# Graph attention from raw, turned x: scores as rows through DRAM, projection one batch further ahead

**Profile.** The page is one execution under the profiler, slowest core; times in us unless marked ns, Lnnn a source line. Parts: engine busy times, 40 slices in busy tenths (PEclk is TensorE's granted clock), DMA queues, the critical chain, the costliest instruction groups (busy, mean ns, idle before and its releaser), DMA issues. The chain is left out here.

```text
span 703.3 us, 13818 instructions; the slowest of 8 cores (693.0 to 703.3 us)
## 1 busy us (share of the span) xinstructions
PE 617.8 (88%) x3959; PEld 530.4 (75%) x3959; DVE 543.8 (77%) x1561; ACT 460.9 (66%) x944; POOL 408.2 (58%) x574
## 2 busy tenths in 40 slices
PE   3579999999976989999999999999987979987884
PEld 3368998989864778888888888888874567875562
DVE  5338979777757678999999999999964667724896
ACT  1188887878827678888888888888842223405572
POOL 3622554451331378888888998888895452401452
PEclk9989999999976699999999999999995989998898
DMA  7720000000000000000000000000000000000001
GB/s 193 188 73 1 1 1 2 1 1 1 1 1 24 5 9 11 11 11 10 11 12 10 11 12 10 12 11 11 9 1 0 1 0 2 1 0 1 1 1 30
DMA packets 21290, 12.24 MB, mean 17 GB/s; under 512 B 5048, under 2 KB 19360, under 8 KB 21216
## 3 DMA queue, kind: packets, MB, share of 16 engines
q1 hardware_dynamic: 19584, 11.10, 6.3%
q10 hardware_dynamic: 1632, 0.27, 0.2%
HBM read 8.47 MB, written 0.79 MB: 13 GB/s over the span
## 5 line engine op out<-in xcount | busy, mean ns | idle before, releaser
L1235 DVE SCALAR_TENSOR_TENSOR mb_conv<-mb_b_proj,conv_w,mb_conv 128x511 f32<-128x511 f32 (+1 forms) x141 | 104.2, 743 | 7.2 <-ACT mb_conv L1028 4.6
L581 PE MATMUL gat_b_o<-gat_wh,gat_probs_t 128*128 128x128 f32 x512 | 72.1, 285 | 4.8 <-ACT gat_probs_t L669 4.3
L922 PEld LDWEIGHTS mb_b_y<-mb_xdt,mb_seg_exp 128*128 128x128 f32 x512 | 68.8, 195 | 3.6
L1187 POOL TENSOR_TENSOR mb_y_gated<-mb_y,mb_z 128x256 f32<-128x256 f32 x64 | 51.7, 808 | 33.7 <-DVE mb_y L1285 32.7
L581 PEld LDWEIGHTS gat_b_o<-gat_wh,gat_probs_t 128*128 128x128 f32 x512 | 65.4, 200 | 6.2 <-ACT gat_probs_t L669 6.1
L922 PE MATMUL mb_b_y<-mb_xdt,mb_seg_exp 128*128 128x64 f32 x512 | 65.4, 272 | 0.0
L1247 DVE TENSOR_TENSOR mb_seg_exp<-mb_seg_exp,mb_xh 128x512 f32<-128x512 f32 x64 | 56.2, 879 | 5.9 <-ACT mb_seg_exp L1061 5.9
L1168 POOL TENSOR_TENSOR mb_xdt<-mb_xh,dt 128x256 f32<-128x256 f32 x64 | 40.6, 634 | 24.6 <-ACT mb_xh L1073 17.3
L1061 ACT ACTIVATE mb_seg_exp<-mb_b_seg 128x512 f32<-128x512 f32 x64 | 38.3, 598 | 18.4 <-PE mb_b_seg L887 17.5
L1170 POOL TENSOR_TENSOR mb_xd<-mb_xh,d_wide 128x256 f32<-128x256 f32 x64 | 48.0, 751 | 0.0
L654 ACT ACTIVATE gat_leaky<-gat_masked,gat_wh 128x512 f32<-128x512 f32 x64 | 45.5, 716 | 2.1
(11 more groups left out here) (333 smaller groups left out, 1988.4 us busy)
## 6 DMA issues: line engine op xcount, KB each, us to landing
X<-in_x SPq DMA_DIRECT2D x16, 256.0 KB, 6.3
mb_ct<-mb_xbc SPq DMA_DIRECT2D x16, 128.0 KB, 2.2
seg_rows_in<-cum_rows SPq DMA_DIRECT2D x128, 2.0 KB
adj<-in_adj SPq DMA_DIRECT2D x4, 256.0 KB, 4.8
w<-in_L_ffn_W SPq DMA_DIRECT2D x2, 512.0 KB
seg_rows_in<-cum_rows SPq DMA_DIRECT2D x64, 4.0 KB
w<-in_L_ffn_Wo SPq DMA_DIRECT2D x1, 512.0 KB
out<-ex_out SPq DMA_DIRECT2D x2, 256.0 KB, 2.4
```

Of the source, the lines that this page charges most:

```text
L581: mm = pe.matmul(b_o[u][:, t * P:(t + 1) * P], PT[t % 2][:, s, :], WH[b % RING][:, s, 0:128], start=(s == 0), stop=(s == T - 1))
L922: mm = pe.matmul(bank[:, HD * h:HD * h + HD], ES[q % 4][:, h, :], XDT[q % 2][:, HD * h:HD * h + HD], start=True, stop=True)
L1187: pool.tensor_tensor(YG[q % 2][:, 0:INNER], Y[q % 2][:, :], ZS[b % 2][:, c, :], ALU.mult).then_inc(S("y_ready"), 1)
L1235: op = dve.scalar_tensor_tensor(out=dst, in0=bank_of(b, k)[:, 0:N - back], scalar=m.CW[:, g, 3 - back:4 - back], in1=dst, op0=ALU.mult, op ...
```

**Old kernel.**

| what | value |
|---|---|
| time, median of 3 runs | 706.73 us (703.93 to 708.09) |
| the profiled execution: its time / span of its slowest core | 705.0 us / 703.3 us |
| spans of the 8 cores | 693.0 to 703.3 us |
| mean granted TensorE clock by core, share of full speed | 0.938 to 0.956 |
| busy: TensorE, VectorE, ScalarE, GpSimd | 617.8, 543.8, 460.9, 408.2 us |

**Computes.**

```python
def _layernorm(x, axis=-1, eps=1e-05):
    m = jnp.mean(x, axis=axis, keepdims=True)
    v = jnp.var(x, axis=axis, keepdims=True)
    return (x - m) / jnp.sqrt(v + eps)
...
    def _L0_gnn_ref(h, adj_matrix, W, a):
        ...
        Wh = jnp.einsum('bnf,fo->bno', h, W)
        a1, a2 = (a[:Fout, 0], a[Fout:, 0])
        s1 = Wh @ a1
        s2 = Wh @ a2
        e = s1[:, :, None] + s2[:, None, :]
        e = jnp.where(e >= 0, e, ALPHA * e)
        e = jnp.where(adj_matrix[None] == 0, -jnp.inf, e)
        attention = jax.nn.softmax(e, axis=-1)
        h_prime = jnp.einsum('bij,bjo->bio', attention, Wh)
        return h_prime
...
    x = x + _L0_gnn_ref(_layernorm(x, axis=-1), adj, L0_gnn_W, L0_gnn_a)
    x = x + _L0_ffn_ref(_layernorm(x, axis=-1), L0_ffn_W_in, ...)
```

**Change tried.**

- The host passes x twice: with each partition's four tiles side by side, and turned per batch (features on the partitions). The four transposes, the copy of h and the norming on GpSimd are left out.
- The projection uses raw x. The weights have each column's mean taken off, which makes up for the mean of x, and the product is scaled by 1/std when it is copied out of PSUM. The weights have 130 columns: W, W a1, W a2.
- s2 is now column 129 of the product. GpSimd gathers it, a DMA stores it to DRAM (16 bytes from each partition), and a second one loads it to all 128 partitions as a row, which VectorE reads in SBUF with a step of four elements.
- `setup` makes masks, the attention weights and the scale factors alone. L, the mask of edges, the turned output weights, all statistics and the first own power move into `attention`; the other loads are issued between the batches there. Iteration b projects batch b + 4.

```diff
-    for dst, src in later:
-        sp.dma_start(dst, src).then_inc(m.later_loaded, 16)
-    sp.wait_ge(m.later_loaded, 16 * len(later))
+    return later
+
+
+def load_x(sp, m, IN, b):
+    sp.dma_start(m.X[:, b * N:(b + 1) * N], IN["x_rows"][b]).then_inc(m.x_loaded[b // 2], 16)
+
+
+def load_xt(sp, m, IN, b):
+    sp.dma_start(m.XT[b % 4][:, :], IN["x_turned"][b]).then_inc(m.xt_loaded[b % 4], 16)
...
+                load_xt(sp, m, IN, 0)
+                load_x(sp, m, IN, 0)
+                load_x(sp, m, IN, 1)
+                load_xt(sp, m, IN, 1)
                 for t in range(T):
-                    sp.dma_start(ADJ[:, t, :], IN["adj"][t * P:(t + 1) * P, :]).then_inc(S(f"adj_loaded{t}"), 16)
-                sp.dma_start(m.RT[:, :, 0, :], IN["own"].rearrange("(t p) f -> p t f", p=P)).then_inc(S("own_loaded"), 16)
-                def load_x(b):
-                    sp.dma_start(tiles(m.X[:, b * N:(b + 1) * N]),
-                                 IN["x"][b].rearrange("(t p) d -> p t d", p=P)).then_inc(m.x_loaded[b // EACH], 16)
-
-                for b in range(m.FIRST):
-                    load_x(b)
-
-                for dst, src in ((m.WIN[:, :], IN["L0_ffn_W_in"]), (m.DTB[:, :], wide(IN["L0_ffn_dt_bias"], 4)),
-                                 (m.BLIN[:, :], wide(IN["L0_ffn_b_lin"], 128)), (m.AH[:, :], wide(IN["L0_ffn_A_log"], 4))):
-                    sp.dma_start(dst, src).then_inc(S("soon_loaded"), 16)
-                for b in range(m.FIRST, B):
-                    load_x(b)
+                    sp.dma_start(m.NEGM[:, t, :], IN["adj"][t * P:(t + 1) * P, :]).then_inc(m.adj_loaded, 16)
+                load_x(sp, m, IN, 2)
+                load_xt(sp, m, IN, 2)
+                load_x(sp, m, IN, 3)
...
+                pe.wait_ge(S("weights_loaded"), 16 * 2)
+                pe.transpose(b_turn[:, 0:128], W0[:, :], m.IDENT[:, :]).then_inc(S("turned"), 1)
+                pe.wait_ge(S("turned_copied"), 1)
+                pe.matmul(b_small[:, 0:2], WT[:, :], A12[:, :], start=True, stop=True).then_inc(S("small_products"), 1)
+                pe.wait_ge(S("w_raw"), 2)
+                pe.matmul(b_small[:, 256:386], m.ONES[:, :], WRAW[:, :], start=True, stop=True).then_inc(S("w_sums"), 1)
...
+                dve.tensor_copy(WRAW[:, 0:128], W0[:, :]).then_inc(S("w_raw"), 1)
+                dve.wait_ge(S("small_products"), 1)
+                dve.tensor_copy(WRAW[:, 128:130], b_small[:, 0:2]).then_inc(S("w_raw"), 1)
+                dve.wait_ge(S("w_sums"), 1)
+                dve.scalar_tensor_tensor(out=m.WEXT[:, :], in0=b_small[:, 256:386], scalar=-1.0 / P, in1=WRAW[:, :],
+                                         op0=ALU.mult, op1=ALU.add)
...
-        RING = 4
-        H = [mem.sb(f"gat_h{u}", P, T, P) for u in range(2)]
-        HTS = [mem.sb(f"gat_ht{u}", P, N) for u in range(2)]
-        WH = [mem.sb(f"gat_wh{k}", P, T, 129) for k in range(RING)]
+        RING = 5
+        WH = [mem.sb(f"gat_wh{k}", P, T, 130) for k in range(RING)]
+        S2 = [mem.sb(f"gat_s2_rows{k}", P, N) for k in range(3)]
+        S2C = [mem.sb(f"gat_s2_column{u}", P, T) for u in range(2)]
...
-        OWN_HALVES = {b: i for i, b in enumerate((4, 5, 7, 8, 10, 11))}
+        OWN_HALVES = {b: i for i, b in enumerate((1, 2, 4, 5, 7, 8, 10, 11))}
 
         def own_half(i):
-            return i // 2 + 2, i % 2
+            return i // 2 + 1, i % 2
...
-                load_later(sp, m, IN)
+                def s2_rows(b):
+                    sp.wait_ge(S("s2_column"), b + 1)
+                    sp.dma_start(m.s2[b].rearrange("(p t) -> p t", t=T), S2C[b % 2][:, :]).then_inc(S("s2_stored"), 16)
+                    sp.wait_ge(S("s2_stored"), 16 * (b + 1))
+                    wait(sp, S("masked"), (b - 2) * T)
+                    sp.dma_start(S2[b % 3][:, :], wide(m.s2[b], N)).then_inc(S(f"s2_loaded{b % 3}"), 16)
+
+                load_xt(sp, m, IN, 3)
...
+                    if b + 4 < B:
+                        load_x(sp, m, IN, b + 4)
+                        load_xt(sp, m, IN, b + 4)
+                    while b and n < len(later) and n < 3 * b:
+                        dst, src = later[n]
+                        sp.dma_start(dst, src).then_inc(m.later_loaded, 16)
+                        n += 1
+                sp.wait_ge(m.later_loaded, 16 * len(later))
...
-                def norm(b):
-                    wait(pool, S("h_turned"), b - 1)
-                    wait(pool, S("x_rstd"), 2 * (b - m.FIRST + 1))
-                    for t in range(T):
-                        q = b * T + t
-                        pool.tensor_scalar(H[b % 2][:, t, :], m.X[:, q * P:(q + 1) * P], m.NMEAN[:, q:q + 1],
-                                           m.RSTD[:, q:q + 1], ALU.add, ALU.mult).then_inc(S("h_ready"), 1)
...
+                def s2_column(b):
+                    pool.wait_ge(S("wh_ready0"), b + 1)
+                    pool.wait_ge(S("wh_ready1"), b + 1)
+                    wait(pool, S("s2_stored"), 16 * (b - 1))
+                    pool.tensor_copy(S2C[b % 2][:, :], WH[b % RING][:, :, 129]).then_inc(S("s2_column"), 1)
...
-                    dve.tensor_copy(WH[b % RING][:, 0:2, :], b_wh[0][:, 0:260].rearrange("p (t n) -> p t n", t=2)[:, :, 0:129])\
+                    dve.tensor_tensor(WH[b % RING][:, 0:2, :], b_wh[0][:, 0:260].rearrange("p (t n) -> p t n", t=2),
+                                      m.RSTD[:, b * T:b * T + 2].unsqueeze(2).broadcast_to([P, 2, 130]), ALU.mult)\
                        .then_inc(S("wh_ready0"), 1)
...
-                    dve.wait_ge(S("s2_ready"), b + 1)
+                    dve.wait_ge(S(f"s2_loaded{b % 3}"), 16 * (b // 3 + 1))
                     for t in ts:
                         wait(dve, S("leaky_made"), (b - 2) * T + t + 1)
-                        dve.tensor_tensor_reduce(ZM[u][:, t, :], b_s2[:, :], m.NEGM[:, t, :], 1.0, 3 * NEG, ALU.add,
-                                                 ALU.max, TOP[u][:, t:t + 1]).then_inc(S("masked"), 1)
+                        dve.tensor_tensor_reduce(tiles(ZM[u][:, t, :]), S2[b % 3][:, :].rearrange("p (n t) -> p t n", t=T),
+                                                 tiles(m.NEGM[:, t, :]), 1.0, 3 * NEG, ALU.add, ALU.max,
+                                                 TOP[u][:, t:t + 1]).then_inc(S("masked"), 1)
...
+                x_stats(0)
+                x_stats(1)
+                keep_wh(0)
+                for t in range(T):
+                    laplacian(t)
+                keep_wh(1)
+                x_stats(2)
+                keep_wh(2)
+                no_edges()
+                for t in range(T):
+                    diagonal(t)
+                dve.wait_ge(S("mask_known"), 1)
+                x_stats(3)
+                keep_wh(3)
+                mask(0, range(T))
+                tops(0)
+                out_weights()
+                mask(1, range(T))
+                tops(1)
+                x_stats(4)
...
+                    if b + 4 < B:
+                        keep_wh(b + 4)
                     if b + 2 < B:
-                        keep_wh(b + 2)
                         mask(b + 2, range(T))
...
-                def transposes(b):
-                    wait(pe, S("ht_ready"), b)
-                    wait(pe, S("dt_raw"), b - 5)
-                    wait(pe, S("own_copied"), sum(k <= b - 3 for k in OWN_HALVES))
-                    for t in range(T):
-                        pe.wait_ge(S("h_ready"), b * T + t + 1)
-                        mm = pe.transpose(b_turn[:, t * P:(t + 1) * P], H[b % 2][:, t, :], m.IDENT[:, :])
-                    mm.then_inc(S("h_turned"), 1)
-
                 def project(b):
-                    u = b % 2
-                    pe.wait_ge(S("ht_ready"), b + 1)
-                    wait(pe, S("masked"), b * T)
-                    pe.matmul(b_s2[:, :], m.WA2B[:, :], HTS[u][:, :], start=True, stop=True).then_inc(S("s2_ready"), 1)
...
-                for b in range(3):
-                    transposes(b)
-                    project(b)
+                project(0)
+                project(1)
+                pe.wait_ge(m.out_w_loaded, 16 * 3)
+                for g in range(2):
+                    mm = pe.transpose(b_own[:, 128 * g:128 * g + 128], m.WO[:, g, :], m.IDENT[:, :])
+                mm.then_inc(S("wo_turned"), 1)
+                project(2)
+                pe.wait_ge(S("wo_copied"), 1)
+                for g in range(2):
+                    mm = pe.matmul(b_own[:, 256 + 128 * g:384 + 128 * g], WOT[:, 128 * g:128 * g + 128], m.WL[:, :],
+                                   start=True, stop=True)
+                mm.then_inc(S("wf_product"), 1)
+                project(3)
...
                 for b in range(B + 3):
                     if b < B:
                         turn(b, 0)
                         turn(b, 1)
+                    if b + 4 < B:
+                        project(b + 4)
...
-                    if b + 3 < B:
-                        transposes(b + 3)
```

(116 more changed lines are left out.)

119 lines of the change are left out of this document (48 added, 71 removed).

**Forecast.** TensorE was taken to set attention's pace, VectorE then level with it. From 706.7 us, 9 us (13 us over 15 batches, less 4 us moved matmuls) and 7 us at the start come off: about 691 us, range 679 to 705 us.

**After the run.** The edit cost 4.5% of the run time.

The changed kernel takes 736.77 us (median of 4 runs, 734.04 to 737.37), the kernel before 705.33 us beside it: the ratio is 1.0447 (95% interval 1.041 to 1.0483), slower by 31.4 us. The profiled execution has a span of 735.0 us against 703.3 us.

A forecast was written before the change was run, and what follows sets the result against it.

The forecast's parts named there:

- The period of a batch: Steady attention: TensorE work falls from 9.8 to about 8.2 us a batch; with waits the new period is 8.9 us.
- the term for VectorE: Steady attention: VectorE, busy about 8.0 us a batch, then stands level with TensorE.
- TensorE sets the pace, and waits return a part of the gain: Steady attention: TensorE busy 19.6 of each 20 us; waits between TensorE, VectorE and ScalarE lift 8.2 to 8.9 us.
- The way to the other side: Attention's masked add, half as much again: VectorE 1.4 us more a batch, time near 714 us; slower had chance 0.09.
- The start: Start of attention: first masked scores begin at 24 us instead of 31.3 us, taking 7 us off.
- The moved own-row products: First power of the own rows, moved from setup into attention: 32 recorded matmuls at 125 ns, 4 us once.
- Nothing changes behind attention: After attention: no change, so the 9 us and 7 us gains both arrive at the end.

**Why the prediction was wrong.**

The prediction was 691 us, in a range of 679 to 705 us, with 0.82 on faster. Measured were 736.8 us against 705.3 us. The main cause is one operand: the masked add (VectorE adds the row of scores to the mask of missing edges) reads the row in steps of four elements, 16 bytes, and takes 1,092 ns instead of 684 ns, 64 times. With this step alone put back to one element (each score then stands at another neighbour's place), and every transfer as in the change, the add took 686 ns and the kernel 707.2 us: 29.6 of the 31.4 us. Even so it would have missed the range, as the two gains of the forecast, a shorter period and an earlier start, did not come.

- **The period of a batch: forecast 8.9 us, from 9.8 us; measured 13.7 us.** This is the step that failed, and in it the term for VectorE, 8.0 us of work a batch. Measured were 10.3 us. The sum left the masked add at its old price, and the new step costs 4 x 0.41 = 1.6 us a batch. And VectorE had 8.9 us of work in a batch already: the 8.0 us answer to the busy share of fixed windows (79 to 85%) times 9.8 us, and this mean over 60 to 200 us holds the short batches at the end of the stage (5.7, 7.0 and 3.7 us). The steady batches took 9.7 us, and 11.1 us with own-row products (products of the core's own rows with the Laplacian, for a later layer). So 1.6 us less work on TensorE did not bring 8.9 us even without the step: with the add fast again, the step products (for Mamba's step sizes) put ahead of the projection (x times the weights) on TensorE and the masked adds ahead of the weights copy on VectorE, TensorE's work fell to 8.2 us, and the period was 9.8 us.
- **TensorE sets the pace, and waits return a part of the gain: true before, not after.** Before, TensorE was busy 9.45 of 9.73 us. In the changed kernel the pace was set by a ring in which TensorE waits for VectorE's normed x, and VectorE for TensorE's turned probabilities and step products. The transposes and the score product that were taken out stood ahead of the place where TensorE needs the normed x. There it now waits 2.7 us a batch on average (23.5 us in 120 us, 0.4 us before); with the add fast again still 13.1 us in 120 us, 1.2 us a batch, which is most of the 1.6 us that were taken off.
- **The way to the other side was named, its price was not.** The prediction had the slower masked add as the strongest way to be slower, at half as much again and 714 us. It costs 60% more. Against the mean of all steady batches the period rose by 3.0 us (10.8 to 13.8 us), about half of it VectorE's work (8.9 to 10.3 us) and the rest its waits for TensorE (18.1 to 30.0 us in 120 us). Two edits with the slow add kept show what these waits are made of. Work put into TensorE's wait, 16 turns of the identity a batch, held the clock nearer to full speed, halved VectorE's wait for the turned probabilities (20.4 to 9.8 us in 120 us) and made the kernel 6.0 us faster. The step products put ahead of the projection, and the masked adds ahead of the weights copy, cut the wait for the step products from 9.6 to 1.9 us and made it 12.3 us faster. With the add at 686 ns the same two swaps shortened a regular batch from 10.7 to 9.8 us, but not the kernel (706.4 us against 707.2 us). The chance of 0.09 for slower was too low for a price that no row showed.
- **The start: first masked scores forecast at 24 us, measured at 25.0 us.** The time was right, but the 7 us that the sum took off for it did not arrive: the next batches' scores came late through DRAM, and the first batch's reciprocal (VectorE makes one per batch) stood 5.2 us behind the kernel before. With the scores not sent through DRAM it came 12.5 us earlier, and the kernel took 723.4 us. The next two batches took 25.8 us against 17.8 us; the step alone or the trip through DRAM alone undone left them at 24.5 and 24.2 us, and only step, order and trip undone together brought 18.4 us.
- **The moved own-row products.** Forecast at 4 us. They stand in the second and third turn of the loop, among the waits for scores, and no run separates their cost. Later on the changed kernel's batches take 13.6 to 13.8 us with or without such products, as TensorE has waits to put them in; with the add fast again it is 12.3 against 10.7 us.
- **Nothing changes behind attention.** From Mamba's first instruction to the end the changed kernel took 484.2 us against 490.3 us, and six variants of it 484.2 to 486.5 us. These 4 to 6 us in its favour were not in the sum; what gives them was not tested.

The Trainium skill, in "SBUF — State Buffer", section "Door 1: The DMA port swizzle", says that SBUF has cachelines of 16 bytes, and that each access that crosses to a new line pays a penalty. The trace agrees: where every element lies in a new 16 bytes, 512 elements a partition take 0.41 us longer. No other step was tried, so that the line is the reason is not shown.

Left open: how much of the 29.6 us is the added work itself and how much the clock and the order behind it. The runs show that they do not add up: the step, the order (both swaps) and the trip through DRAM, each undone alone, give back 29.6, 12.3 and 13.4 us, 55 us of a loss of 31 us.

**What to carry to other kernels.**

Cut the windows at the unit of the loop, not at round times, and take the share and the period from the same batches: an engine that looks 80% busy (VectorE, in windows of 20 us) can be 92% busy in the batches that count (8.91 of 9.73 us). Before work is taken off the busiest engine, look where in its order that work stands: if it stands ahead of a wait for another engine, the time can become idle time, and for TensorE a lower clock (here 2.4 us of waiting, and a granted clock of 0.58 over the 4.1 us behind it). And when an operand gets a new layout, price the instruction that reads it, not only the transfer that the layout makes possible.

**What the hardware showed that was not expected.**

- The same instruction on the same sizes in SBUF took 686 ns with a step of one element and 1,092 ns with a step of four float32.
- More work made the kernel faster: 16 turns of the identity a batch on TensorE, which nothing reads, raised the cores' mean granted clocks from 0.911 to 0.924 up to 0.931 to 0.939 (profiled executions), and saved 6.0 us.
- GpSimd's small operations grew while VectorE ran masked adds with both operands in SBUF: a copy of 128x4 from 0.19 to 0.93 us and a power of 128x4 from 1.02 to 1.89 us (means, 80 to 200 us); with the add at 686 ns they took at most 0.58 and 1.48 us. With the order changed so that they no longer fall into the masked adds they took 0.19 and 1.02 us. The Trainium skill, in "SBUF — State Buffer", section "Who interferes with whom", says that a VectorE instruction with two inputs in SBUF contends with a GpSimd instruction that reads SBUF; the trace agrees, with these numbers. Between 80 and 200 us of the changed kernel no computing engine waited for either operation; what they cost in time, no run shows by itself.
